# Edge list rows by 14 indirect gathers on POOL, and the second bf16 term on ScalarE, in a graph attention and MoE kernel

## The edit

Each list is stored in HBM four times, shifted by 0, 32, 64 and 96 elements, as rows of 128. DVE works out for each lane of 128 edges which row of which copy holds it, with the start rounded down to a multiple of 32, and POOL fetches the rows by 14 indirect gathers of 128 rows, two after each of its tiles 3 to 9. The 112 row transfers of SP, with their 56 register loads, are gone. The list shifted by one, which was loaded as a third row, is replaced by a comparison within the row and one small transfer between partitions (`prev_last`). The second bf16 term of the destination rows is made on ACT, POOL keeps the two subtractions, and there are three `d_rest` buffers in place of two. Before its first tile store SP now waits for the eight list copies; the DVE list work begins 16 tiles before the end rather than 10.

```diff
-    TAIL = 2560
-    SDL = 1 + E + TAIL
+    ALIGN = 32
+    SHIFTS = P // ALIGN
+    LROWS = 800
...
-        sd_list = dram("sd_list", [2, SDL], I32)
+        src_lists = dram("src_lists", [SHIFTS * LROWS, P], I32)
+        dst_lists = dram("dst_lists", [SHIFTS * LROWS, P], I32)
...
-        d_rest = [front(D) for b in range(2)]
+        d_rest = [front(D) for b in range(3)]
...
-        def projection_tiles(eng, head, tail=None, between=None):
-
-            first, rest = 5, 6
+        def projection_tiles(eng, head, tail=None, between=None, first=5):
+
+            rest = 6
...
-            for k, arr in enumerate((src, dst)):
-                sp.dma_start(sd_list[k, 1:1 + E].rearrange("(a b) -> a b", b=1000),
-                             arr.rearrange("(a b) -> a b", b=1000)).then_inc(list_made, 16)
-            sp.wait_ge(pads_made, 4)
-            sp.dma_start(sd_list[0:1, 0:1], pad_i[0:1, 0:1]).then_inc(list_made, 16)
-            sp.dma_start(sd_list[1:2, 0:1], pad_i[0:1, 1:2]).then_inc(list_made, 16)
-            sp.dma_start(sd_list[1, 1 + E:SDL].rearrange("(p j) -> p j", p=P), tail_i).then_inc(list_made, 16)
-            sp.wait_ge(pads_made, 7)
-            sp.dma_start(sd_list[0, 1 + E:SDL].rearrange("(p j) -> p j", p=P),
-                         zeros.bitcast(I32)[:, 0:TAIL // P]).then_inc(list_made, 16)
+            sp.wait_ge(pads_made, 5)
+            for arr, lists, tail in ((dst, dst_lists, tail_i), (src, src_lists, zeros.bitcast(I32)[:, 0:ALIGN])):
+                for c in range(SHIFTS):
+                    to = lists[c * LROWS:(c + 1) * LROWS, :].rearrange("r e -> (r e)")
+                    n = E - c * ALIGN
+                    rows = max(a for a in range(1, P + 1) if n % a == 0)
+                    sp.dma_start(to[0:n].rearrange("(a b) -> a b", a=rows),
+                                 arr[c * ALIGN:E].rearrange("(a b) -> a b", a=rows)).then_inc(list_made, 16)
+                    sp.dma_start(to[n:].rearrange("(a b) -> a b", b=ALIGN),
+                                 tail[0:LROWS * SHIFTS - n // ALIGN, :]).then_inc(list_made, 16)
...
-            def load_rows(i, g, v):
-                at = sp.value_load(starts[0:1, bass.ds(i, 1)], min_val=0, max_val=E)
-                to = slice(TC * v, TC * (v + 1))
-                sp.dma_start(rows[to, bass.ds(g, 1), 0:2, :],
-                             sd_list[:, bass.ds(at + 1, ET)].rearrange("k (t a e) -> t a k e", t=TC, a=1)).then_inc(rows_loaded, 16)
-                sp.dma_start(rows[to, bass.ds(g, 1), 2, :],
-                             sd_list[1, bass.ds(at, ET)].rearrange("(t a e) -> t a e", t=TC, a=1)).then_inc(rows_loaded, 16)
-
-            for t in range(SB):
+            sp.wait_ge(list_made, 16 * (4 * SHIFTS + 1))
+            sp.wait_ge(first_loaded, 16)
+            dst_flat = dst_lists[0:LROWS, :].rearrange("r e -> (r e)")
+            sp.dma_start(lanes[:, 0:CHECK],
+                         dst_flat[0:P * CHECK].rearrange("(p j) -> p j", p=P)).then_inc(first_loaded, 16)
+            sp.dma_start(lanes[:, CHECK:CHECK + HALO],
+                         dst_flat[CHECK:CHECK + P * CHECK].rearrange("(p j) -> p j", p=P)[:, 0:HALO]).then_inc(first_loaded, 16)
+            for t in range(TT):
                 store_tile(t, t)
-            sp.wait_ge(list_made, 16 * 7)
-            sp.wait_ge(starts_ready, 1)
-            turns = SGS // 2
-            with sp.Fori(0, turns) as h:
-                for k in range(SB):
-                    for v in range(2 * SG * k // SB, 2 * SG * (k + 1) // SB):
-                        load_rows(h * (2 * SG) + v, h * 2 + v // SG, v % SG)
-                    store_tile(h * SB + (SB + k), k)
-            for i in range(2 * SG * turns, ROWT):
-                load_rows(i, i // SG, i % SG)
-            sp.dma_start(lanes[:, 0:CHECK],
-                         sd_list[1, 1:1 + P * CHECK].rearrange("(p j) -> p j", p=P)).then_inc(rows_loaded, 16)
-            sp.dma_start(lanes[:, CHECK:CHECK + HALO],
-                         sd_list[1, 1 + CHECK:1 + CHECK + P * CHECK].rearrange("(p j) -> p j", p=P)[:, 0:HALO]).then_inc(rows_loaded, 16)
-            for t in range(SB + SB * turns, TT):
-                store_tile(t, t)
+                if t == TT - 20:
+                    sp.wait_ge(rows_loaded, 16 * 2 * SGS)
+                    sp.wait_ge(first_loaded, 48)
+                    sp.dma_start(prev_last[1:P, :].unsqueeze(2), dst_rows[0:P - 1, :, P - 1:P],
+                                 allow_slow_non_contiguous=True).then_inc(first_loaded, 16)
...
+            def gather_rows(t):
+
+                if t == 3:
+                    pool.wait_ge(starts_ready, 1)
+                    pool.wait_ge(list_made, 16 * (4 * SHIFTS + 1))
+                g = t - 3
+                if 0 <= g < SGS:
+                    at = bass.IndirectOffsetOnAxis(row_at[:, g:g + 1], 0)
+                    pool.indirect_dma_start(src_rows[:, g, :], None, src_lists, at).then_inc(rows_loaded, 16)
+                    pool.indirect_dma_start(dst_rows[:, g, :], None, dst_lists, at).then_inc(rows_loaded, 16)
+
             def split_tile(t, k):
 
                 b = k % SB
-                v, r = stage[b][0:TP, 2 * D:3 * D], d_rest[k % 2][0:TP, :]
-                hi, mid, lo = (d16[b][0:TP, m * D:(m + 1) * D] for m in range(3))
                 pool.wait_ge(high_ready, t + 1)
-                pool.tensor_tensor(r, v, hi, ALU.subtract).then_inc(split_step, 1)
-                pool.wait_ge(split_step, t * 2 + 1)
-                pool.sem_inc(pool_turn, 1)
-                pool.tensor_copy(mid, r).then_inc(split_step, 1)
-                pool.wait_ge(split_step, t * 2 + 2)
-                pool.tensor_tensor(lo, r, mid, ALU.subtract).then_inc(split_ready, 1)
-            projection_tiles(pool, split_tile)
+                if k >= 3:
+                    pool.wait_ge(split_ready, t - 2)
+                pool.tensor_tensor(d_rest[k % 3][0:TP, :], stage[b][0:TP, 2 * D:3 * D], d16[b][0:TP, 0:D],
+                                   ALU.subtract).then_inc(rest_ready, 1)
+
+            def keep_low(t, k):
+                b = k % SB
+                pool.wait_ge(mid_ready, t + 1)
+                pool.tensor_tensor(d16[b][0:TP, 2 * D:3 * D], d_rest[k % 3][0:TP, :], d16[b][0:TP, D:2 * D],
+                                   ALU.subtract).then_inc(split_ready, 1)
+                if isinstance(t, int) and t < 17:
+                    gather_rows(t)
+            projection_tiles(pool, split_tile, keep_low, None, 17)
...
-            pe.transpose(bank[7][:, 0:P], start_wide, ident[:, :]).then_inc(list_turned, 1)
+            pe.matmul(bank[7][:, P:P + SGS], same_group, row_f[:, :], start=True, stop=True)
+            pe.transpose(bank[6][:, 0:P], start_wide, ident[:, :]).then_inc(list_turned, 1)
...
+            def keep_mid(t):
+
+                act.wait_ge(rest_ready, t + 1)
+                act.copy(d16[t % SB][0:TP, D:2 * D], d_rest[t % 3][0:TP, :]).then_inc(mid_ready, 1)
...
+                    if t >= 3:
+                        keep_mid(t - 3)
...
+                link(dve.tensor_copy(lane_i[:, 3:4], lane_f[:, 2:3]))
+                link(dve.tensor_single_scalar(lane_i[:, 4:5], lane_i[:, 3:4], 7, op=ALU.arith_shift_right))
+                link(dve.tensor_copy(row_of[:, 0:1], lane_i[:, 4:5]))
+                link(dve.tensor_single_scalar(lane_i[:, 4:5], lane_i[:, 3:4], 5, op=ALU.arith_shift_right))
+                link(dve.tensor_single_scalar(lane_i[:, 4:5], lane_i[:, 4:5], SHIFTS - 1, op=ALU.bitwise_and))
+                link(dve.tensor_copy(row_of[:, 1:2], lane_i[:, 4:5]))
+                link(dve.scalar_tensor_tensor(out=row_of[:, 0:1], in0=row_of[:, 1:2], scalar=float(LROWS), in1=row_of[:, 0:1],
+                                              op0=ALU.mult, op1=ALU.add))
+                dve.tensor_scalar(row_f[:, :], iota_f[:, 0:SGS], lane_of[:, 1:2], row_of[:, 0:1], ALU.is_equal, ALU.mult)
                 dve.tensor_copy(start_wide, lane_f[:, 2:3].to_broadcast([P, P])).then_inc(list_spread, 1)
+
+            def group_lanes():
+
+                link(dve.tensor_single_scalar(lane_i[:, 0:1], iota_pi[:, :], SG - 1, op=ALU.bitwise_and))
+                link(dve.tensor_single_scalar(lane_i[:, 1:2], iota_pi[:, :], 3, op=ALU.arith_shift_right))
+                link(dve.tensor_single_scalar(lane_i[:, 2:3], iota_pi[:, :], TC - 1, op=ALU.bitwise_and))
+                link(dve.tensor_copy(lane_of[:, 0:3], lane_i[:, 0:3]))
+                link(dve.tensor_scalar(lane_of[:, 3:4], lane_of[:, 2:3], 0.5, None, ALU.is_gt))
+                group_i = group_of.bitcast(I32)
+                link(dve.tensor_copy(group_i, iota_f[:, :]))
+                link(dve.tensor_single_scalar(group_i, group_i, 4, op=ALU.arith_shift_right))
+                link(dve.tensor_copy(same_group, group_i))
+                link(dve.tensor_scalar(same_group, same_group, lane_of[:, 0:1], None, ALU.is_equal))
 
             def keep_starts():
```

(93 more changed lines are left out.)

## The computation

```python
N, E, D, H = 6250, 100000, 256, 8          # dst is sorted
h = layernorm(layernorm(x))                 # x [N, D]
s, d, v = h @ Wsrc.T + bsrc, h @ Wdst.T + bdst, h @ Wval.T + bval
e = silu(s[src] + d[dst])                   # [E, H, D/H]
score = einsum('ehf,xhf->eh', e, attn)
a = exp(score - segment_max(score, dst)[dst])
a = a / segment_sum(a, dst)[dst]
x = x + silu(segment_sum(v[src] * a[:, :, None], dst) + h)
x = x + layernorm(moe_top2(layernorm(x)) + layernorm(x)) * gamma + beta   # 16 experts, F = 512
```

## Where the time went without the edit

| what | value |
|---|---|
| median of 3 runs | 2352.1 us (2346.84 to 2355.1) |
| profiled execution: time, span | 2351.42 us, 2349.6 us |
| busy share of the span: PE, DVE, ACT, POOL | 76%, 46%, 32%, 54% |
| mean granted TensorE clock | 0.876 |
| chain that ended last, by engine | PE 32%, POOL 30%, issue 14%, DMA 11%, DVE 6%, SP's queue 5% |
| projection, first and last matmuls of tiles | from 24 us to about 261 us |
| first gather of the edge stage (L789) | 269.3 us |
| busy from 210 to 240 us: PE, DVE, ACT, POOL | 28.93, 17.28, 11.34, 17.33 us |

### One profiled run, no edit

How to read it: one execution, slowest core, us unless ns; L and a number is a source line. 1 busy time by engine, 2 the same in 40 slices (tenths; PEclk the granted TensorE clock), 3 DMA queues, 4 the chain that set the end, 5 groups by cost and what they waited for, 6 DMA issues and landing times.

```text
span 2349.6 us, 35174 instructions
## 1 busy us (share of the span) xinstructions
PE 1795.2 (76%) x11014; PEld 1301.0 (55%) x11014; DVE 1081.1 (46%) x2125; ACT 761.2 (32%) x1409; POOL 1260.5 (54%) x1272
## 2 busy tenths in 40 slices
PE   6767679889889898889898887652069999999600
PEld 3334346656656565556565555551048999989500
DVE  3313356656656666656566566244011111111298
ACT  2213243443434433434334433510003433434200
POOL 3324677777777777777777774007741222222210
PEclk9878799999999999999999999755558999999855
DMA  8225688887787877877887876004324254474565
GB/s 206 70 76 152 188 243 239 246 244 228 244 243 230 245 242 233 246 235 236 246 245 233 243 234 142 3 0 118 93 66 142 72 174 125 139 263 142 143 149 128
DMA packets 198377, 419.77 MB, mean 179 GB/s; under 512 B 33711, under 2 KB 104427, under 8 KB 198283
## 3 DMA queue, kind: packets, MB, share of 16 engines
q0 software_dynamic: 82128, 263.38, 37.9%
q1 hardware_dynamic: 84069, 96.12, 14.0%
q10 hardware_dynamic: 32118, 59.54, 9.1%
HBM read 346.45 MB, written 73.27 MB: 179 GB/s over the span
## 4 chain that ended last, share of the span: by engine, by line
PE 32%; POOL 30%; issue 14%; DMA 11%; DVE 6%; SPq 5%; ACT 1%; POOLq 0%; DVEq 0%; ACTq 0%
POOL mem L789 25%; PE psum L1127 8%; PE psum L1138 8%; DMA mem<-sv_table,idx 7%; POOL expert_in L841 4%; PE psum L977 4%; PE psum L938 2%; DMA mem<-results 2%; PE psum L1107 2%; SPq L630 2%; PE psum L1077 2%; PE psum L899 2%; PE psum L933 1%; SPq L632 1%; SPq L634 1%
## 5 line engine op out<-in xcount | busy, mean ns | idle before, releaser
L789 POOL DMA_INDIRECT mem<-sv_table,idx x848 | 915.3, 1079 | 262.8 <-issue 254.0
L977 PE MATMUL psum<-mem 128*120 128x264 f32 x1696 | 435.8, 403 | 3.1 <-DVE mem L1599 3.1
L1234 ACT ACTIVATE mem<-psum 128x1024 f32<-128x1024 f32 x212 | 217.0, 1023 | 559.0 <-PE psum L938 558.5
L938 PE MATMUL psum<-ident,mem 128*128 128x128 f32 x1696 | 237.3, 285 | 144.2 <-DMA mem<-sv_table,idx 144.1
L977 PEld LDWEIGHTS psum<-mem 128*120 128x120 f32 x1696 | 311.5, 193 | 61.5 <-issue 3.5
L933 PE MATMUL psum<-mem 120*128 120x512 bf16 x1272 | 313.7, 383 | 13.5 <-DVE mem L1553 13.5
L938 PEld LDWEIGHTS psum<-ident,mem 128*128 128x128 f32 x1696 | 199.4, 145 | 216.1 <-DMA mem<-sv_table,idx 195.4
L848 POOL DMA_INDIRECT results<-mem,result_row x114 | 110.4, 968 | 363.7 <-DVE mem L2007 340.3
L1589 DVE TENSOR_TENSOR mem<-mem,psum 128x1024 f32<-128x1024 f32 x212 | 244.6, 1216 | 1.8
L1127 PE MATMUL psum<-mem 128*128 128x128 f32 x1824 | 225.8, 277 | 3.9 <-ACT mem L1381 1.7
L1127 PEld LDWEIGHTS psum<-mem 128*128 128x128 f32 x1824 | 215.0, 193 | 6.6 <-issue 3.6
(11 more groups left out here) (209 smaller groups left out, 1876.8 us busy)
## 6 DMA issues: line engine op xcount, KB each, us to landing
mem<-in_w SPq DMA_DIRECT2D x78, 512.0 KB, 5.0
mem<-rel_rows ACTq DMA_DIRECT2D x53, 480.0 KB, 6.4
mem<-expert_in SPq DMA_DIRECT2D x114, 128.5 KB, 2.1
expert_in<-mem ACTq DMA_DIRECT2D x52, 276.5 KB, 7.6
mem<-sv_table,idx POOLq DMA_INDIRECT x848, 4.1
sv_table<-mem SPq DMA_DIRECT2D x53, 240.0 KB, 2.5
mem<-results POOLq DMA_DIRECT2D x12, 840.0 KB, 10.8
d_table<-mem SPq DMA_DIRECT2D x53, 180.0 KB, 2.3
```

The source lines that it names most:

```text
L789: pool.indirect_dma_start(ring[b][:, j, 0:2 * D], None, sv_table, bass.IndirectOffsetOnAxis(idx[b][:, j:j + 1], 0)).then_inc(gathered[b][c ...
L938: ins = pe.matmul(z[:, kk, j * P:(j + 1) * P], ring[b][:, c * J + j, kk * P:(kk + 1) * P], ident[:, :], is_transpose=True, start=False, st ...
L977: ins = pe.matmul(acc_bank[0:TP, 0:ACC], onehot[:, j, :], ring[b][:, j, D:SLOT], start=(j == 0), stop=(j == TC - 1))
L1234: act.activation(ring[b][:, c * J:(c + 1) * J, 0:D].rearrange("p j (k e) -> p j k e", k=KB), zT[c % 2].rearrange("p k (j e) -> p j k e", j ...
```

## Timing with the edit

Run time went down by 3.1%.

| | before | after |
|---|---|---|
| median | 2353.6 us (4 runs, 2346.84 to 2356.56) | 2279.95 us (4 runs, 2275.0 to 2280.98) |
| ratio | | 0.9687, 95% interval 0.9661 to 0.9713: faster |
| profiled execution, span | 2351.42 us, 2349.6 us | 2280.7 us, 2278.8 us |
| first gather of the edge stage | 269.3 us | 202.8 us |
| first to last gather | 1172.5 us | 1167.1 us |

The account below looks back on a forecast made before the run. The prediction took the projection to be bound by SP's queue, where row loads delay table stores and PE waits. 74 us saved less 17 given back made 57 us, so 2295 us, range 2276 to 2320 us.

Parts of the forecast that it names:

- Main cause: Projection: SP's row loads delay the table stores, six stage buffers fill and PE waits; removing them saves 74 us.
- The size of the saving: Projection, 48 to 196 us: 26 tiles at 5.69 us each go at 2.86 us, saving 74 us.
- the sum of what is given back: Costs in projection and at the end: 7, 4, 4 and 2 us, 17 us in all.
- The list copies: Ahead of x loads and first store: eight instead of two move 2.4 MB more, 10.5 us, 7 reaching PE.
- The extra small DVE operations before the first tile: Before the first tile or its lane gather: some 17 more chained operations of about 0.2 us, 4 us lost.
- POOL's gathers: Seven projection tiles, two gathers beside two subtractions: 3.9 us against 2.8, 7 us behind, 4 us after buffers.
- The DVE list work and the end: DVE list work and one more crossing at the end: 2 us lost.
- The edge stage doesn't depend on when it starts: Edge stage, after the projection: an earlier start leaves it unaffected; no size given.
- The way to the other side: Projection: ACT, POOL, ACT, POOL returns buffers late, two 2.86 us turns a tile, about 2417 us; given little, slower 0.04.

## Looking back

### Why the prediction was right, and which terms were mis-sized

**Main cause: right, and shown.** The prediction said 2295 us (74 us saved, 17 us given back); the kernel took 2280 us. It said that SP's queue, filled with row loads, held back the table stores, so that the six stage buffers stayed full and PE waited. In the kernel before, DVE waited 97.9 us between 40 and 200 us for a table store to land; after the change it waits for none. With the 56 register loads and 112 transfers put back on SP, with all else left changed, the kernel took 2334.6 us instead of 2280 us. It is the sum of SP's time between stores that counts, against PE's 2.79 us a tile, and it counts beyond a threshold: the transfers alone made a turn of three rows 3.7 us and left the time where it was (2281.9 us), so did the register loads alone (2276.1 us), both made the turn 6.5 us and cost 55 us, and twice the transfers with no register load also made it 6.5 us and cost 52 us (2331.9 us). While SP is behind, PE goes at SP's pace: in turns of three rows SP needed 7.24 us in the kernel before, 6.47 us with both put back and 6.49 us with the transfers doubled, and PE's tiles took 7.25, 6.46 and 6.46 us.

A small overrun is absorbed: with the transfers alone, up to 0.9 us a tile for 18 tiles, the first gather of the edge stage came at 209.2 us, 6.4 us later than in the changed kernel; the six buffers, and the later tiles, which have no rows between their stores, cover the rest. An overrun of up to 3.7 us a tile, with both, put it at 260.9 us.

A lower clock is not what makes these tiles long: from 78 to 100 us the granted clock was 0.77, 0.91 and 0.92 in these three kernels, and in each PE's tile stays within 0.03 us of SP's turn. Slower landing is not the cause either. In the issue tables from 40 to 200 us the stores of the destination rows land as fast before (first line) as after the change (second line), though the DMA engines are less busy before (0.29 against 0.52 of the stretch from 48 to 196 us). The stores were issued late:

```profile
d_table<-mem SPq DMA_DIRECT2D x30, 180.0 KB, 2.3
d_table<-mem SPq DMA_DIRECT2D x53, 180.0 KB, 2.1
```

What the profile shows as an SP transfer is its issue, not its movement; the Trainium skill, Perfetto Trace Analysis, section "DMA Instruction — HWDGE (DVE, Sync)", says so. The trace agrees: a row load takes SP 0.34 us, while its data land in 1.7 us by the issue table. The Trainium skill, Perfetto Trace Analysis, section "DMA Optimizations", says that it may help to spread transfers over the engines that can issue them where the making of descriptors is the limit. Here a similar step, which also made 14 gathers of 112 transfers, was worth 74 us, though what filled SP was issue time together with register loads.

**The size of the saving: 74 us predicted for 26 tiles, 72 us measured over 17.** The prediction spread the loss evenly, at 5.69 us a tile over the 148 us from 48 to 196 us. The tiles show a different shape with nearly the same sum. Up to the 18th tile the buffers cover SP's lag, and then 17 tiles take 7.2 us each. The starts of tiles on PE, in us:

| tile | before | after | after, behind or ahead |
|---|---|---|---|
| 3rd | 31.00 | 31.10 | 0.1 behind |
| 12th | 59.90 | 60.55 | 0.65 behind |
| 16th | 71.90 | 74.61 | 2.7 behind |
| 18th | 77.62 | 80.33 | 2.7 behind |
| 35th | 199.99 | 130.69 | 69.3 ahead |
| 53rd, the last | 255.46 | 188.32 | 67.1 ahead |
| first gather of the edge stage | 269.3 | 202.8 | 66.5 ahead |

From the 18th to the 35th tile the kernel before takes 122.4 us and the changed one 50.4 us: 72.0 us. Of these 5.5 us are given back, 2.7 before and 2.8 behind that stretch, where the prediction had 17.

**The step that failed is the sum of what is given back.** Each term of it:

- The list copies, 7 us predicted: none is seen. The sixth tile's first weight product begins at 42.6 us with them and began at 42.3 us without, although SP issues its first table store at 43.3 us instead of 36.4 us. The six buffers cover that.
- The extra small DVE operations before the first tile, 4 us predicted: 0.2 us. The first projection matmul is at 24.2 us against 24.0 us. The operations are there, but the lane gather that PE waits for landed in 9.7 us instead of 12.8 us and started 1.4 us later only. That landing is in part luck of one execution: in the other traced kernels that have these operations the first matmul comes at 24.1 to 25.6 us.
- POOL's gathers, 4 us predicted, out of seven tiles at 3.9 us on POOL: about 2 us, lost between the 12th and the 16th tile. POOL took 3.69 us in each of the seven, much as predicted, and the buffers hid more of it than predicted: PE ran at 3.70 us in three tiles only. What reaches PE comes through the second term on ACT, which made ACT wait for POOL there (4 times, 4.8 us in total). With that term back on POOL, POOL was slower (4.4 to 4.8 us a tile) and PE kept 2.79 us.
- The DVE list work and the end, 2 us predicted: 2.8 us from the 35th tile to the first gather of the edge stage, near the forecast. The parts were not measured one by one. The small transfer between partitions comes in here: SP's next store issue took 5.3 us behind it, and DVE's wait of 2.5 us follows; the link between them is read from the times alone.

One term was missing: ACT's copy of the second term adds about 0.3 us to one tile in each batch of x, the one in which ACT also takes the square root for the next batch (3.9 us in the changed kernel and in the kernel before with that term alone moved to ACT, 3.6 us in the kernel before and in the changed kernel with the term back on POOL). It is part of the 2.7 us and of the 2.8 us.

**The edge stage doesn't depend on when it starts: neither shown nor refuted.** From first to last gather it took 1172.5 us before and 1167.1 us after, and these 5.4 us, with the smaller cost given back, are why the time fell by 74 us and not 57. But over eight traced kernels with the same edge stage it took 1160.5 to 1173.0 us, in no order with its start (1160.5 us when it began at 261 us, 1173.0 us when it began at 196 us). So the 5.4 us lie within what this stage does anyway. What sets it apart was not tried.

**The way to the other side didn't come.** The prediction's rival was that the chain ACT, POOL, ACT, POOL would return stage buffers so late that each tile takes two turns, about 2417 us in all. But after the change most tiles without gathers or list work took 2.79 us. The chain did cost something, but through ACT's order and not through the buffers.

**The second bf16 term on ScalarE brought nothing by itself.** Moved alone in the kernel before, it left the time where it was (ratio 1.0013, 0.9995 to 1.0031). Undone in the changed kernel, it gave 2277.6 us against 2280 us, with the first gather of the edge stage 7 us sooner, of which 1.7 us came from a higher clock in one early tile. The gain is that of the row loads.

### What to carry to other kernels

Where stores share an in-order queue with other work, add up the issuing engine's time from store to store, register loads and loop arithmetic included, and compare it with the time of a tile. Below that, or a little above with buffers to spare, such work was free here; above it, all of the rest was paid in every tile once the buffers were full, and it mattered little which part was taken away as long as the sum fell below. Before moving a step to an engine with time to spare, look at what it will wait for there: an engine with time to spare that works in order passes another's delay on to everything behind it, as ACT did in three tiles here.

### What the runs showed of the hardware

- A register load on SP shows no row in the timelines and still takes time; the view of its line alone has 56 of them at 0.27 us each, single ones up to 1.35 us. Where a pair of transfers followed the stores, SP's gap before it was 1.70 us with a register load and 0.04 us without; between later pairs it was 0.73 us against 0.04 us. A transfer to 16 partitions took SP 0.46 us from start to start.
- The same 212 matmuls of the projection kept PE busy for 121.8 us before, at a granted clock of 0.87, and for 104.8 us after, at 0.99; single ones took 0.59 us or up to 1.2 us, the slow ones after PE had been waiting. In the slow stretch the lower clock cost nothing on top of the waits, since PE's tiles there were as long as SP's turns. It did cost 1.7 us in the third tile, which took 4.5 us at 0.57 and 2.8 us at 1.00 in other runs.
- A transfer between partitions with 4-byte pieces (`prev_last`, 127 by 7 words) took SP 0.84 us to issue, and the store behind it 5.27 us instead of 0.41 us.
- Eight copies of 390 KB within HBM instead of two, next to the loads of x, moved nothing that PE waited for: the third tile began 0.1 us later, the DMA engines' share from 30 to 60 us rose from 0.70 to 0.98, and PE issued 88 matmuls in it instead of 91, with POOL's gathers already begun. The table stores issued up to 60 us landed in 6.6 and 6.8 us instead of 2.6 and 2.3 us, and the buffers covered that.
